# GpSimd's subtractions in 256-column pieces, and two masks moved in VectorE's order

## The edit

Each GpSimd tensor operation is issued as operations of 256 columns: a half of `sum_weight` as four subtractions and then four additions, a `split` as four, a subtraction for W2 as two. The semaphore counts that others wait for are multiplied to match, and the load of the first two blocks of x_res waits for all of the weight sum as before. In VectorE's program the masks of batches 6 and 7 (`cut(6)`, `cut(7)`) stand ahead of the transposes of batches 8 and 9; from block 3 on the order is as it was.

```diff
--- before.py
+++ after.py
@@ -122,6 +122,7 @@
         hid_ps = [psum(f"hid_ps{m}", [P, TOK]) for m in range(4)]
         out_ps = [psum(f"out_ps{c}", [P, D]) for c in range(4)]
         q_ps = [out_ps[m][:, 0:P] for m in range(KD)]
+        PAIRS = (slice(0, 2), slice(2, 4))
         COLS = (slice(0, D // 2), slice(D // 2, D))
 
         def res_tile(b, c):
@@ -242,7 +243,7 @@
             load_pair(3)
             sp.wait_ge(s_tr, 5)
             load_pair(4)
-            sp.wait_ge(s_wsum, 2)
+            sp.wait_ge(s_wsum, 8)
             load_res(0)
             load_res(1)
             sp.wait_ge(s_wT, 2)
@@ -272,16 +273,19 @@
 
             for k in range(KD):
                 pool.wait_ge(s_w2_cut, k + 1)
-                nc.gpsimd.tensor_tensor(w2_lo[:, k], by_chunk(w2_sb)[:, k], w2_cut[:, k], ALU.subtract
-                                        ).then_inc(s_w2_rest, 1)
+                for m in PAIRS:
+                    nc.gpsimd.tensor_tensor(w2_lo[:, k, m], by_chunk(w2_sb)[:, k, m], w2_cut[:, k, m], ALU.subtract
+                                            ).then_inc(s_w2_rest, 1)
 
             def sum_weight(h):
-                rows = slice(h * OB // 2, (h + 1) * OB // 2)
+                rows = [slice(r, r + OB // 8) for r in range(h * OB // 2, (h + 1) * OB // 2, OB // 8)]
                 pool.wait_ge(s_cmp, 2 * h + 2)
                 pool.wait_ge(s_r, QUADS * DMA)
-                nc.gpsimd.tensor_tensor(r_in[:, rows], r_in[:, rows], w_in[:, rows], ALU.subtract).then_inc(s_wsub, 1)
-                pool.wait_ge(s_wsub, h + 1)
-                nc.gpsimd.tensor_tensor(r_in[:, rows], r_in[:, rows], w_gt[:, rows], ALU.add).then_inc(s_wsum, 1)
+                for r in rows:
+                    nc.gpsimd.tensor_tensor(r_in[:, r], r_in[:, r], w_in[:, r], ALU.subtract).then_inc(s_wsub, 1)
+                for i, r in enumerate(rows):
+                    pool.wait_ge(s_wsub, 4 * h + i + 1)
+                    nc.gpsimd.tensor_tensor(r_in[:, r], r_in[:, r], w_gt[:, r], ALU.add).then_inc(s_wsum, 1)
 
             def split(n):
                 b = n // 2
@@ -289,8 +293,9 @@
                 pool.wait_ge(s_cut, n - FIRST + 1)
                 if b >= DIRECT + 2:
                     pool.wait_ge(s_two, KD * (b - DIRECT - 1))
-                nc.gpsimd.tensor_tensor(x_lo[:, s, :, cols], xT[:, s, :, cols], x_cut[:, n % 2],
-                                        ALU.subtract).then_inc(s_x_lo, 1)
+                for k in range(KD):
+                    nc.gpsimd.tensor_tensor(x_lo[:, s, k, cols], xT[:, s, k, cols], x_cut[:, n % 2, k],
+                                            ALU.subtract).then_inc(s_x_lo, 1)
 
             sum_weight(0)
             split(4)
@@ -298,8 +303,9 @@
             sum_weight(1)
             for k in range(KD):
                 pool.wait_ge(s_w2_lo, k + 1)
-                nc.gpsimd.tensor_tensor(w2_df[:, k], w2_hi[:, k].bitcast(F32), w2_lo[:, k].bitcast(F32),
-                                        ALU.subtract).then_inc(s_w2_df, 1)
+                for m in PAIRS:
+                    nc.gpsimd.tensor_tensor(w2_df[:, k, m], w2_hi[:, k, m].bitcast(F32), w2_lo[:, k, m].bitcast(F32),
+                                            ALU.subtract).then_inc(s_w2_df, 1)
 
             for n in range(FIRST + 2, B):
                 split(n)
@@ -384,7 +390,7 @@
             threshold(0, (2, 3))
             upper(5)
             for k in range(KD):
-                act.wait_ge(s_w2_rest, k + 1)
+                act.wait_ge(s_w2_rest, 2 * (k + 1))
                 nc.scalar.mul(w2_lo[:, k], w2_lo[:, k].bitcast(F32), A).then_inc(s_w2_lo, 1)
             threshold(1, (0, 1))
             upper_weight(0)
@@ -419,7 +425,7 @@
                 p, b = divmod(n, 2)
                 dve.wait_ge(s_x_second[b] if p == 1 else s_x_third[b] if p == 2 else s_x_in[p], DMA * QUADS)
                 if p >= DIRECT + 2:
-                    dve.wait_ge(s_x_lo, 2 * (p - DIRECT - 1))
+                    dve.wait_ge(s_x_lo, 2 * KD * (p - DIRECT - 1))
                 elif p >= 2:
                     dve.wait_ge(s_cls, KD * (p - 1))
                 nc.vector.transpose(
@@ -484,18 +490,18 @@
                 dve.wait_ge(s_xs, KD * (n + 1))
                 if n >= FIRST + 2:
                     dve.wait_ge(s_x_hi, n - FIRST - 1)
-                    dve.wait_ge(s_x_lo, n - FIRST - 1)
+                    dve.wait_ge(s_x_lo, KD * (n - FIRST - 1))
                     dve.wait_ge(s_x_df, n - FIRST - 1)
                 else:
                     dve.wait_ge(s_w2_hi, KD)
-                    dve.wait_ge(s_w2_rest, KD)
+                    dve.wait_ge(s_w2_rest, 2 * KD)
                 nc.vector.tensor_scalar(x_cut[:, n % 2].bitcast(I32), xT[:, s, :, cols].bitcast(I32), UPPER, None,
                                         ALU.bitwise_and).then_inc(s_cut, 1)
 
             def differ(n):
                 b = n // 2
                 s, cols = slot_of(n)
-                dve.wait_ge(s_x_lo, n - FIRST + 1)
+                dve.wait_ge(s_x_lo, KD * (n - FIRST + 1))
                 if b >= DIRECT + 2:
                     dve.wait_ge(s_three, KD * (b - DIRECT - 1))
                 nc.vector.scalar_tensor_tensor(x_df[:, s, :, cols], x_lo[:, s, :, cols].bitcast(F32), -A,
@@ -524,7 +530,7 @@
 
             def transpose_weight(h):
                 rows = slice(h * OB // 2, (h + 1) * OB // 2)
-                dve.wait_ge(s_wsum, h + 1)
+                dve.wait_ge(s_wsum, 4 * (h + 1))
                 nc.vector.transpose(wT[:, :, COLS[h]].rearrange("p j (n t) -> p n j t", t=BLK),
                                     r_in[:, rows].rearrange("p n (r j) -> p n j r", r=BLK)).then_inc(s_wT, 1)
 
@@ -570,10 +576,21 @@
             for c in range(TILES):
                 finish(0, c)
             differ(4)
-            for b in range(DIRECT, BLOCKS):
+            cut(6)
+            differ(5)
+            cut(7)
+            transpose_batch(8)
+            finish(1, 0)
+            finish(1, 1)
+            differ(6)
+            transpose_batch(9)
+            finish(1, 2)
+            finish(1, 3)
+            for m in range(KD - 1):
+                hidden(DIRECT, m)
+            for b in range(DIRECT + 1, BLOCKS):
                 first, ahead = 2 * b + 2, 2 * b + 4
-                if b > DIRECT:
-                    hidden(b - 1, 3)
+                hidden(b - 1, 3)
                 differ(2 * b + 1)
                 if ahead < B:
                     transpose_batch(ahead)
@@ -626,7 +643,7 @@
                     nc.tensor.matmul(hid_ps[m][:], w2_hi[:, k, m], x_hi[:, b % 2, k], start=(k == 0), stop=False)
 
             def lower_pass(b, m):
-                pe.wait_ge(s_x_lo, 2 * (b - DIRECT + 1))
+                pe.wait_ge(s_x_lo, 2 * KD * (b - DIRECT + 1))
                 pe.wait_ge(s_w2_lo, KD)
                 for k in range(KD):
                     mm = nc.tensor.matmul(hid_ps[m][:], w2_lo[:, k, m], x_lo[:, b % 2, k], start=False, stop=(k == KD - 1))
@@ -634,7 +651,7 @@
 
             def third_pass(b, m):
                 pe.wait_ge(s_x_df, 2 * (b - DIRECT + 1))
-                pe.wait_ge(s_w2_df, KD)
+                pe.wait_ge(s_w2_df, 2 * KD)
                 pe.wait_ge(s_turned, KD * (b - DIRECT) + m + 1)
                 for k in range(KD):
                     mm = nc.tensor.matmul(hid_ps[m][:], w2_df[:, k, m], x_df[:, b % 2, k],
```

## The computation

```python
# x: 16 x 256 x 512, cond: 16 x 256, W3: 256 x 512, W2, weight, rram: 512 x 512, all float32
q   = relu(cond @ W3 + b3)                              # 16 x 512
s   = x.sum(axis=1, keepdims=True)
y   = (256 * x + s) * q[:, None, :]
h   = relu(y @ W2 + b2)                                 # hidden layer, 4096 tokens x 512
x_q = where(h > 0.33, 0.5, 0)                           # h is never negative
w_q = where(weight > 0.2, 0.6, where(weight < -0.2, -0.6, 0))
out = x + einsum("bsd,od->bso", x_q, w_q + rram)
```

## The kernel as it stood

| What | Value |
|---|---|
| Median of 3 runs | 178.25 us (177.99 to 179.7) |
| The profiled execution's own time | 178.27 us |
| Its span | 176.5 us |
| TensorE matmul busy | 163.6 us, 93% |
| VectorE busy | 123.4 us, 70% |
| ScalarE busy | 95.7 us, 54% |
| GpSimd busy | 54.3 us, 31% |
| TensorE from 85 us to 160 us | 75.00 us busy of 75.00 |
| TensorE idle before the first upper pass (L626), then once more there | 5.3 us, then 1.6 us |
| One mask of 128x1024 on VectorE at 34.24 us, at 66.66 us | 0.69 us, 0.65 us |
| DMA | 29.00 MB, 164 GB/s |

### Profiler output for the unedited kernel

The page is one execution under the profiler, slowest core; times in us unless marked ns, Lnnn a source line. Parts: engine busy times, 40 slices in busy tenths (PEclk is TensorE's granted clock), DMA queues, the critical chain, the costliest instruction groups (busy, mean ns, idle before and its releaser), DMA issues.

```text
span 176.5 us, 2165 instructions
## 1 busy us (share of the span) xinstructions
PE 163.6 (93%) x704; PEld 135.0 (77%) x704; DVE 123.4 (70%) x151; ACT 95.7 (54%) x220; POOL 54.3 (31%) x30
## 2 busy tenths in 40 slices
PE   7989999980999999699999999999999999999793
PEld 2889997740789988488888888888888888888583
DVE  3589999999779599994968396929651567034533
ACT  2054695981978962619960997089807950410000
POOL 3000069298998005503430144004500550000000
PEclk9999999996599999999999999999999999999999
DMA  5999999990019940993498039801750175013124
GB/s 170 234 236 234 238 204 212 237 247 19 0 50 346 395 164 0 243 341 129 132 280 305 0 118 261 338 0 63 224 194 0 63 198 218 0 59 119 59 95 146
DMA packets 31339, 29.00 MB, mean 164 GB/s; under 512 B 1728, under 2 KB 22496, under 8 KB 31328
## 3 DMA queue, kind: packets, MB, share of 16 engines
q1 hardware_dynamic: 30256, 28.07, 58.2%
q10 hardware_dynamic: 1008, 0.79, 1.5%
q0 software_dynamic: 64, 0.00, 0.0%
HBM read 20.47 MB, written 8.39 MB: 164 GB/s over the span
## 4 chain that ended last, share of the span: by engine, by line
PE 67%; DVE 18%; issue 6%; ACT 3%; DVEq 0%; ACTq 0%
PE out_ps L657 27%; PE hid_ps L626 10%; PE hid_ps L632 10%; PE hid_ps L640 10%; DVE xT L425 6%; PE hid_ps L665 5%; PE hid_ps L670 4%; DVE x_cut L492 3%; DVE x_res L520 2%; DVE wT_lo L534 2%; DVE x_res L515 1%; DVE x_sum L478 1%; ACT w_lo L388 1%; DVE wT L528 1%; DVE x_df L501 1%
## 5 line engine op out<-in xcount | busy, mean ns | idle before, releaser
L657 PE MATMUL out_ps<-wT_lo,hid 128*128 128x512 f32 (+1 forms) x144 | 50.9, 364 | 1.1 <-issue 0.9
L657 PE MATMUL out_ps<-wT_hi,hid 128*128 128x512 f32 (+1 forms) x144 | 50.7, 363 | 0.0
L292 POOL TENSOR_TENSOR x_lo<-xT,x_cut 128x1024 fp32r<-128x1024 f32 x12 | 29.3, 2439 | 64.3 <-DVE x_cut L492 64.3
L321 ACT ACTIVATE xT<-xT,coef,q_scale 128x256 f32<-128x256 f32 x64 | 33.4, 592 | 8.0 <-DVE coef L442 5.9
L515 DVE SCALAR_TENSOR_TENSOR x_res<-out_ps,x_res 128x512 f32<-128x512 f32 x31 | 21.2, 685 | 23.1 <-PE out_ps L657 23.1
L657 PEld LDWEIGHTS out_ps<-wT_lo,hid 128*128 128x128 f32 x144 | 27.1, 188 | 6.0 <-issue 1.3
L626 PE MATMUL hid_ps<-x_hi,w_hi 128*128 128x512 f32 x96 | 24.7, 413 | 6.9 <-ACT x_hi L345 5.3
L349 ACT ACTIVATE hid_ps<-hid_ps 128x512 f32<-128x512 f32 x24 | 13.9, 580 | 31.7 <-PE hid_ps L632 31.7
L425 DVE STREAM_TRANSPOSE xT<-x_in 128x1024 f32<-128x1024 f32 x15 | 30.6, 2041 | 0.4 <-PE hid_ps L670 0.3
L657 PEld LDWEIGHTS out_ps<-wT_hi,hid 128*128 128x128 f32 x144 | 27.2, 189 | 4.3
L626 PEld LDWEIGHTS hid_ps<-x_hi,w_hi 128*128 128x128 f32 x96 | 19.1, 201 | 12.1 <-ACT x_hi L345 8.0
(11 more groups left out here) (52 smaller groups left out, 135.1 us busy)
## 6 DMA issues: line engine op xcount, KB each, us to landing
x_res<-in_x SPq DMA_DIRECT2D x8, 1024.0 KB, 7.4
out<-x_res SPq DMA_DIRECT2D x31, 256.0 KB, 2.2
x_in<-in_x SPq DMA_DIRECT2D x20, 256.0 KB, 5.3
x_in<-in_x SPq DMA_DIRECT2D x20, 128.0 KB, 5.4
w_sb<-in_L_cond_W SPq DMA_DIRECT2D x5, 256.0 KB, 6.3
x_res<-in_L_ffn_weight SPq DMA_DIRECT2D x4, 256.0 KB, 6.3
x_res<-in_L_ffn_rram_variation SPq DMA_DIRECT2D x4, 256.0 KB, 6.9
w_sb<-in_L_cond_W ACTq DMA_DIRECT2D x1, 256.0 KB, 2.8
```

Of the source, the lines that this page charges most:

```text
L292: nc.gpsimd.tensor_tensor(x_lo[:, s, :, cols], xT[:, s, :, cols], x_cut[:, n % 2], ALU.subtract).then_inc(s_x_lo, 1)
L321: nc.scalar.activation(part, part, ACT.Identity, bias=coef[:, n, k:k + 1], scale=q_scale[:, n, k:k + 1]).then_inc(s_xs, 1)
L657: mm = nc.tensor.matmul(bank[:, cols], hid[:, b % 2, k, c * P:(c + 1) * P], w[:, k, cols], start=(k == 0 and w is wT_lo), stop=(k == KD - ...
```

## On the chip

The kernel now needs 2.0% more time.

The changed kernel takes 182.57 us (median of 4 runs, 181.61 to 183.42) against 178.12 us before (median of 4, 177.61 to 179.7): 4.45 us slower. The ratio is 1.0202, with a 95% interval of 1.0138 to 1.0265. Ratios in this document compare fast runs alone and medians are of all runs, so the quotient of two medians can differ from the ratio beside it (here it is 1.025, inside the interval). The profiled execution took 183.37 us, with a span of 181.4 us.

A forecast was written before the change was run, and what follows sets the result against it. The prediction took TensorE as the bound, with only its waits of 5.3 and 1.6 us able to move. It summed 178.25 + 1.1 us, less some slack for shorter pieces, to 179.3 us, range 177.7 to 181.1.

The forecast's parts named there:

- what bounds the kernel: TensorE, busy without a gap from 74 us; the time can only move in its two waits of 5.3 and 1.6 us.
- the early gain: Mask of batch 5 ends near 38.6 us instead of 43.2, saving some 4 us of TensorE's first wait.
- when the weight sum ends: GpSimd's sum of the second weight half: 24 pieces from 34.9 us take 15.8 us; with VectorE's turns, near 53.6 us.
- VectorE's turns between them: VectorE operations between GpSimd's 24 pieces: 1.8 us for three fast operations and 1.07 for the first low part.
- the second low part: VectorE's step after the second weight half's transposes: ends at 58.6 to 58.9 us, 1.0 to 1.2 us later than now.
- the clock: Risk of a lower granted clock after TensorE's new waits near 44 and 55 us: up to 2 us more, 181.3 us.
- the new order: VectorE's moved masks: same operations, no gain at TensorE's second wait; mask of batch 7 up to 0.3 us more.

## Afterwards

### Why the prediction missed: 4.45 us slower where 1.1 us was forecast

The main cause is that the second half of the transposed weight reaches TensorE 2.8 us later than before, because GpSimd's pieces are slower than whole operations and VectorE's last step on that half then waits for still more pieces. With the pieces alone and the old order of the masks, the kernel was 1.3% slower (ratio 1.0131, interval 1.0078 to 1.0184), and VectorE finished that half 2.77 us late. With whole operations from the split of batch 4 up to the difference of W2, it finished only 0.69 us late; the ratio was 1.0109 instead of 1.0202 to 1.0237, though its interval of 1.0039 to 1.0179 overlaps theirs. Two smaller losses come on top: 0.9 us of VectorE's work behind it, and in the first profile 1.5 us of a lower TensorE clock. Lateness is counted here from the start of the mask of batch 4 in each trace.

**Right: what bounds the kernel, and that the early gain would not reach the end.** The mask of batch 5 was forecast to end near 38.6 us; it ended at 38.1 us instead of 43.2. TensorE's 5.3 us wait shrank to 0.9 us. The gain turned into waits of 4.4 us for x_lo and 3.1 us for the second weight half.

**Right, in part by luck: when the weight sum ends.** It was forecast for 53.6 us and came at 53.53 us. Three errors nearly cancel in that. A piece was taken as 0.66 us and measured 0.70 (2.81 us for four); 24 of them make 16.8 us, 1.0 us more than forecast, where the six whole operations took 14.3 us. VectorE's turns between them cost 1.73 us for the three fast operations (with what was left of the mask of batch 4) and 0.96 us for the first low part, 0.2 us less than the 2.87 us reckoned. And the queue was counted from 34.9 us but began at 34.19 us.

**Wrong: that the second low part would wait for one piece.** The low part is VectorE's last step on the weight half. The prediction let it end, "with a turn waited for", at 58.6 to 58.9 us, which against the 57.6 us of before is 1.0 to 1.3 us late and not 1.0 to 1.2. It ended at 60.16 us, 1.08 us after GpSimd's last piece (at 59.08 us), though a piece had ended at 58.4 us. It got no turn there. With GpSimd's difference of W2 held back until this step was done, it took 1.18 us instead of 2.66, and TensorE's wait for it was 1.3 us. So the missed turns are 1.5 us of the forecast's error. The rows of before could not show them, since there a single operation was left to wait for (2.19 us in all). Why the first low part and the three fast operations got their turns and this one did not is open.

**Wrong by its place: the clock.** The prediction had a lower granted clock as a risk of up to 2 us, outside the sum, and its range stopped at 181.1 us, short of its own 181.3 us for that risk. In the first profile of the changed kernel the granted clock fell to the lower level at about 61 us, behind the wait of 3.1 us, and the product of blocks 0 and 1 ran at that level until about 64.6 us: the last tile of block 0 came 4.25 us late where the low part was 2.77 us late, so 1.5 us. In another execution of the same kernel, where TensorE came to that wait later and it lasted 2.1 us, it did not fall there. With matmuls on zeros in that wait it fell behind the next one, in the one execution profiled, and the upper pass of block 3 took 5.49 us instead of 3.91. The kernel before had its fall too, behind its 5.3 us wait, but there TensorE had slack to lose: it still waited 0.3 us for the low part afterwards. Now two later waits have no such slack behind them.

**Too small: VectorE between the last tile of block 0 and the hidden mask of block 2.** The prediction reckoned the new order at up to 0.3 us. That stretch is 11.50 us before, and 12.43 and 12.42 us in the two traces of the changed kernel, 0.9 us more. The mask of batch 7 takes 1.01 us instead of 0.69, the difference of batch 6 1.43 to 1.45 instead of 1.23, and each of the two masks starts 0.13 us after the difference ahead of it, where VectorE's operations otherwise overlap a little. With the pieces alone the stretch is 0.4 us longer, since there the difference of batch 6 waits 0.43 us for them. The prediction also looked at the order only together with the pieces. By itself, with whole operations, it made the kernel 2.3% slower (ratio 1.0228): the mask of batch 7 took 2.67 us behind a whole GpSimd operation, the hidden mask came 2.38 us late, and the pass behind it ran at the lower clock (6.30 us instead of 3.92). So the two parts of the change are each a loss alone, and they do not add up, because the pieces take away most of that wait.

**The sum in a later trace of the changed kernel, where no clock fall lay on the way:** 2.78 us for the weight half and 0.92 us for the VectorE stretch make 3.70 us at the hidden mask; the medians of the runs taken with it (183.25 and 179.67 us) differ by 3.6 us. In the first trace the clock adds 1.5 us, and the span is 4.9 us longer. The weight half itself adds up like this in the first trace. Its sum ends 3.24 us later, but before the change VectorE was busy until 51.5 us, 1.0 us past that sum; so the transpose starts 2.26 us later, and the low part, 2.66 us instead of 2.19, adds 0.47 us.

On the waits themselves the traces bear out the Trainium skill, page "SBUF — State Buffer", section "SBUF: two separate sides": GpSimd and a VectorE operation in a 2-port mode or with two SBUF inputs hold a shared port pair by "an exclusive lock, not a bandwidth split", for the whole instruction. Masks of 0.69 us took 2.83 and 2.67 us beside an operation of 2.4 us and 1.0 to 1.2 us beside pieces of 0.7 us; the transposes took 2.0 to 2.1 us beside either. The prediction took it that the one that waits is served when the piece under way ends, and the low part of 2.66 us shows that this does not always hold.

### What to carry to other kernels

Cutting an engine's operations into pieces shortens what its neighbour waits, but each extra piece costs (0.14 us here, for (2.81 − 2.39) / 3), and GpSimd was on the way to the next thing that TensorE needed: count the whole queue ahead of the next deadline, and not the wait that goes away. Before moving an operation of VectorE that was seen to wait for GpSimd, look at what GpSimd will be doing at its new place. And if a wait is sure to be short only when turns are given, keep the other engine's work that nobody needs yet out of that stretch; holding it back brought 1.5 us of a step of 2.66 us here.

### What the runs showed of the hardware that was not expected

- Behind a queue of GpSimd pieces of 0.70 us, a VectorE subtraction got no turn at a piece's end: it ended 1.08 us after the last piece in the changed kernel, in the one with the pieces alone and in the one with matmuls on zeros (2.62 to 2.68 us instead of 1.18). Ahead of it, in the same kernels, another subtraction and three fast operations did get theirs.
- It works the other way round too: with the new order and whole operations, the remainder of batch 6 on GpSimd took 3.31 us instead of 2.4 beside a VectorE difference with two inputs in SBUF.
- The granted clock fell behind TensorE waits of 3.9, 3.1, 2.9 and 2.5 us in some executions, and stayed at 1.00 behind waits of 2.8, 2.6, 2.5 and 2.1 us in others; the changed kernel's two traces differ in it. Where it fell on the way to the end, it cost 1.3 to 2.4 us.
